# A recurrent layer's output behind all feed-forward chunks, the next layer's projections behind it, and chunk work between the steps of the recurrent chain

**Trace summary.** One profiled execution on the slowest core, in us unless ns is written; L12 is line 12 of the kernel. 1 busy time (PEld: TensorE's weight loads), 2 busy tenths in 40 slices (PEclk: granted clock), 3 DMA queues, 4 the chain that ended last, 5 costly groups with the idle time before them and its releaser, 6 DMA issues.

```text
span 1213.3 us, 22107 instructions
## 1 busy us (share of the span) xinstructions
PE 1106.9 (91%) x6833; PEld 934.7 (77%) x6833; DVE 827.2 (68%) x2280; ACT 605.2 (50%) x1422; POOL 544.0 (45%) x662
## 2 busy tenths in 40 slices
PE   5988796999899999998989999998899998999997
PEld 4867685777667779966767777996799997899995
DVE  4866657687988865658867876566766665665666
ACT  3436463521112345557747856555455554555552
POOL 6647573751446452235424426324353442444431
PEclk9999997999899999999999999999999999999999
DMA  7215123130004023422102163343011110110101
GB/s 247 89 53 205 29 65 109 57 122 20 1 8 182 1 93 117 136 69 60 34 17 45 43 238 102 117 131 105 28 43 35 43 35 27 37 42 26 52 0 35
DMA packets 48181, 87.81 MB, mean 72 GB/s; under 512 B 9505, under 2 KB 28321, under 8 KB 47521
## 3 DMA queue, kind: packets, MB, share of 16 engines
q1 hardware_dynamic: 41536, 72.98, 19.1%
q0 software_dynamic: 3968, 8.85, 2.5%
q10 hardware_dynamic: 2592, 4.92, 1.2%
HBM read 61.23 MB, written 19.20 MB: 66 GB/s over the span
## 4 chain that ended last, share of the span: by engine, by line
PE 63%; DVE 21%; ACT 8%; issue 4%; DMA 2%; POOL 2%; SPq 1%; DVEq 0%; POOLq 0%; ACTq 0%
PE ps L290 19%; PE ps L292 17%; PE ps L291 17%; DVE a_ptl L1918 4%; PE ps L1894 3%; DVE a_p L1853 2%; ACT a_pth L1910 2%; ACT a_p L1861 2%; PE ps L460 1%; DVE x L1607 1%; PE ps L941 1%; DMA rg_wf<-in_rglru 1%; DVE xl L454 1%; DVE x L1122 1%; PE ps L960 1%
## 5 line engine op out<-in xcount | busy, mean ns | idle before, releaser
L1879 POOL TENSOR_SCALAR a_p<-a_p,small 128x128 f32<-128x128 f32 (+3 forms) x256 | 132.0, 532 | 219.9 <-DVE small L1870 219.8
L1861 ACT ACTIVATE a_p<-a_p,small 128x128 f32<-128x128 f32 (+3 forms) x256 | 141.6, 554 | 77.3 <-DVE small L1853 75.1
L1918 DVE TENSOR_TENSOR a_ptl<-ps,a_pth 128x384 fp32r<-128x384 f32 (+1 forms) x192 | 106.6, 596 | 61.7 <-ACT a_pth L1910 61.5
L290 PE MATMUL ps<-xh,wh 128*128 128x512 f32 x304 | 125.9, 414 | 9.2 <-DVE xl L454 8.1
L291 PE MATMUL ps<-xl,wh 128*128 128x512 f32 x304 | 122.7, 404 | 0.0
L292 PE MATMUL ps<-xh,wl 128*128 128x512 f32 x304 | 122.7, 404 | 0.0
L1910 ACT ACTIVATE a_pth<-ps 128x384 fp32r<-128x384 f32 (+1 forms) x192 | 90.3, 524 | 59.3 <-PE ps L1894 59.2
L1853 DVE CUSTOM_DVE_ANT_0 a_p<-ps,maskrow 128x128 f32<-128x128 f32 (+3 forms) x256 | 111.7, 483 | 4.8 <-PE ps L292 2.1
L402 POOL TENSOR_TENSOR rstd<-veps,nhalf 128x4 f32<-128x4 f32 x24 | 25.9, 1079 | 174.9 <-DVE veps L346 174.9
L494 POOL TENSOR_TENSOR wl<-raw,wh 128x256 fp32r<-128x256 f32 (+1 forms) x64 | 86.2, 1347 | 5.3
L1894 PE MATMUL ps<-ident,a_p 128*128 128x128 f32 x640 | 83.7, 277 | 5.2 <-DVE a_ptl L1918 2.2
(11 more groups left out here) (366 smaller groups left out, 3352.8 us busy)
## 6 DMA issues: line engine op xcount, KB each, us to landing
raw<-in_w SPq DMA_DIRECT2D x32, 384.0 KB, 3.2
raw<-in_qk SPq DMA_DIRECT2D x16, 512.0 KB, 3.5
raw<-moe_x SPq DMA_DIRECT2D x60, 128.0 KB, 2.3
moe_y<-m_y SPq DMA_DIRECT2D x60, 128.0 KB
m_raw<-in_ex SPq DMA_DIRECT2D x8, 608.0 KB, 7.5
m_a<-in_ex SPq DMA_DIRECT2D x8, 608.0 KB, 5.5
raw<-in_v SPq DMA_DIRECT2D x16, 256.0 KB
moe_x<-drh SPq DMA_DIRECT2D x8, 480.0 KB, 6.1
```

What stands on the lines that cost most here:

```text
L290: pe.matmul(o, l[0], r[0], start=start, stop=False, skip_group_check=True)
L1861: s.activation(p[:, par, P_AT[i]:P_AT[i + 1]], p[:, par, P_AT[i]:P_AT[i + 1]], ACT.Exp, bias=h_nmx[:, par, i:i + 1], scale=scale, accum_ou ...
L1879: g.tensor_scalar(pp, pp, h_inv[:, par, i:i + 1], 1.0, ALU.mult, ALU.mult).then_inc(sem("at_norm"), 1)
L1918: ins = v.tensor_tensor(dst, ps[:, bank, 0:cols], f32(hi), ALU.subtract)
```

**Starting point.**

| | before |
|---|---|
| median of 3 runs | 1217.06 us (1214.54 to 1221.54) |
| the profiled execution | 1215.54 us, span 1213.3 us |
| TensorE busy | 1106.9 us, 91% of the span |
| VectorE busy | 827.2 us, 68% |
| ScalarE busy | 605.2 us, 50% |
| GpSimd busy | 544.0 us, 45% |
| chain that ended last | TensorE 63%, VectorE 21%, ScalarE 8% |
| TensorE busy in 180 to 200 us | 13.12 of 20 us, granted clock 0.74 |
| TensorE busy in 160 to 180 us | 20.00 of 20 us, granted clock 1.00 |

**Computes.**

```python
x = x + 0.5 * ffn(layernorm(x))     # units 0 (batch 0), 1 (batch 1)
x = x + rglru(layernorm(x))         # units 2 (batch 0), 3 (batch 1)
x = x + 0.5 * ffn(layernorm(x))     # units 4 (batch 0), 5 (batch 1)

def ffn(x):                         # 256 -> 1024 -> 256
    return (silu(x @ w_gate.T) * (x @ w_up.T)) @ w_down.T

def rglru(x):
    xr, y = split(x @ W_xy.T)
    xc = causal_conv1d(xr)          # 4 taps
    gate_x, gate_a = sigmoid(blockdiag(xc, ig)), sigmoid(blockdiag(xc, ag))
    log_a = -8 * gate_a * softplus(a_param)
    norm_x = xc * gate_x * sqrt(-expm1(2 * log_a))
    h = scan(exp(log_a), norm_x)    # h[t] = a[t] * h[t-1] + norm_x[t]
    return (gelu(y) * h) @ W_resid.T
```

**Patch.** The recurrent output of unit 2 goes behind all eight chunks of unit 1; layer 3's x and y products go behind it, still ahead of unit 4. Layer 3's norm now comes ahead of unit 4's, so `LN_AT` and `NORM_ACT` lose their exchange of 3 and 4, and transposes 3 and 4 get banks 4 and 2. The chunk work of ScalarE is split in `silu` and `hi`, that of VectorE in `chunk_h` and `chunk_lo`, and these stand between steps of the recurrent chain. The softplus steps and the scatter addresses move from the end of unit 0 into unit 1, the recurrent weights' splits go one or two chunks later, and five scatters on GpSimd move into unit 4. The core of the diff:

```diff
-        LN_AT = {u: u for u in range(N_UNITS)} | {20: 19, 19: 20, 4: 3, 3: 4}
+        LN_AT = {u: u for u in range(N_UNITS)} | {20: 19, 19: 20}
...
-            return {1: 2, 14: 2, 18: 2, 19: 6}.get(u, 0)
+            return {1: 2, 3: 4, 4: 2, 14: 2, 18: 2, 19: 6}.get(u, 0)
...
+            if u == 1:
+                pe_ready(pe, 1)
+                gate_up(0)
+                gate_up(1)
+                gate_up(2)
+                pe.wait_ge(sem("d_cmb"), 3)
+                pe_T(pe, 2)
                 down(0)
-                pe_rg_x(pe, r)
+                down(1)
+                pe_rg_x(pe, 2)
+                pe_rg_y(pe, 2)
+                gate_up(3)
+                down(2)
+                pe_rg_gates(pe, 2, 0)
+                gate_up(4)
+                down(3)
+                pe_rg_gates(pe, 2, 1)
+                gate_up(5)
+                down(4)
+                gate_up(6)
+                gate_up(7)
+                down(5)
+                down(6)
+                down(7)
+                pe_rg_out(pe, 2)
+                pe_warm(pe, 14, 2)
+                pe_T(pe, 3)
+                pe_warm(pe, 8, 2)
+                pe_rg_x(pe, 3)
+                pe_T(pe, 4)
+                pe_rg_y(pe, 3)
+            elif u == 4:
+                pe_ready(pe, 4)
+                gate_up(0)
+                gate_up(1)
+                pe_rg_gates(pe, 3, 0)
+                down(0)
+                pe_rg_gates(pe, 3, 1)
                 gate_up(2)
                 down(1)
                 gate_up(3)
-                pe_rg_y(pe, r)
                 down(2)
                 gate_up(4)
+                gate_up(5)
                 down(3)
-                pe_rg_gates(pe, r, 0)
-                gate_up(5)
+                gate_up(6)
                 down(4)
-                pe_rg_gates(pe, r, 1)
-                gate_up(6)
+                pe_rg_out(pe, 3)
+                gate_up(7)
                 down(5)
-                gate_up(7)
-                pe_rg_out(pe, r)
                 down(6)
-                pe_warm(pe, 12, 2)
                 down(7)
-                pe_T(pe, 4 if u == 1 else 5)
-                pe_warm(pe, 12, 2)
+                pe_T(pe, 5)
+                pe_warm(pe, 10, 2)
...
+            if u == 1:
+                dve_stats(v, 2)
+                dve_combined(v)
+                dve_places(v)
                 chunk(0)
                 chunk(1)
...
+                chunk_h(2)
+                dve_softplus_rest(v)
+                chunk_lo(2)
...
+                dve_rg_in(v, 2)
+                chunk_h(5)
+                dve_rg_scan(v, 2, 0)
+                chunk_lo(5)
+                dve_rg_scan(v, 2, 1)
+                chunk_h(6)
+                dve_rg_gated(v, 2)
+                chunk_lo(6)
+                chunk(7)
+                dve_rg_gated_lo(v, 2)
+                dve_residual(v, 1, 0.5, ready)
+                dve_stats(v, 3)
+                dve_residual(v, 2, 1.0, [("rg_out", 1), ("rg_out", 2)], rg_o)
+                dve_stats(v, 4)
+                dve_T(v, 3)
+                dve_rg_pad(v, 3)
+                dve_rg_conv(v, 3, 0)
+                dve_T(v, 4)
...
-            if u == 0 and j == 7:
-                dve_softplus_rest(v)
...
-            if u == 0 and j == 0:
-                act_rg_weights(s, 2)
-                act_rg_weights(s, 3)
+            if u == 0 and j <= 1:
+                act_rg_weights(s, 2 * j)
+                act_rg_weights(s, 2 * j + 1)
...
-            pool_scatter(g, range(6, 10))
+            pool_chunks(g, 4, 0, 0)
+            pool_ln(g, 3)
             pool_ln(g, 4)
-            pre(4)
-            pool_ln(g, 3)
+            pool_chunks(g, 4, 0, 1)
+            pool_scatter(g, range(6, 11))
...
-            act_rg_weights(s, 0)
-            act_rg_weights(s, 1)
```

More of the change, by code:

```diff
@@ L346, in dve_stats @@
             v.tensor_scalar(veps[:, b, :], mv[:, b, :, 1], EPS, None, ALU.add).then_inc(sem("ln_veps"), 1)
-        NORM_ACT = (1, 2, 4, 3, 5, 6, 7, 8, 11, 12, 13, 17, 20, 19)
+        NORM_ACT = (1, 2, 3, 4, 5, 6, 7, 8, 11, 12, 13, 17, 20, 19)
         def act_norm(s, u):
@@ L641, in act_router @@
             s.activation(ex, dl, ACT.Exp).then_inc(sem("rt_exp"), 1)
-        RG_OF = {1: 2, 4: 3}
         def pe_ffn(pe, u):
@@ L675, in down @@
                 last.then_inc(sem("w_used"), 1)
[L677 to L684, removed]
-                down(0)
-                pe_rg_x(pe, r)
+            if u == 1:
[5 more added lines that the diff above has]
+                pe_T(pe, 2)
+                down(0)
+                down(1)
[28 more added lines that the diff above has]
+                pe_rg_gates(pe, 3, 1)
                 gate_up(2)
@@ L689, in pe_ffn @@
                 gate_up(3)
-                pe_rg_y(pe, r)
                 down(2)
                 gate_up(4)
+                gate_up(5)
                 down(3)
-                pe_rg_gates(pe, r, 0)
-                gate_up(5)
+                gate_up(6)
                 down(4)
-                pe_rg_gates(pe, r, 1)
-                gate_up(6)
+                pe_rg_out(pe, 3)
+                gate_up(7)
                 down(5)
-                gate_up(7)
-                pe_rg_out(pe, r)
                 down(6)
-                pe_warm(pe, 12, 2)
                 down(7)
-                pe_T(pe, 4 if u == 1 else 5)
-                pe_warm(pe, 12, 2)
-            else:
+                pe_T(pe, 5)
+                pe_warm(pe, 10, 2)
+            else:
+                pe_ready(pe, u)
+                gate_up(0)
+                gate_up(1)
                 down(0)
@@ L721, in act_ffn, with silu @@
             f0, g0 = FFN_AT[u], RING0[u]
-            def chunk(j):
+            def silu(j):
                 p = j % 2
@@ L728, in chunk, with hi @@
                 s.activation(ffn_s[:, p, :], ps[:, 2 + p, :], ACT.Silu).then_inc(sem("ffn_silu"), 1)
+            def hi(j):
+                p = j % 2
                 s.wait_ge(sem("ffn_h"), f0 + 1 + j)
@@ L732, in chunk @@
                 s.activation(ffn_hh[:, p, :], ffn_hf[:, p, :], ACT.Copy).then_inc(sem("ffn_hi"), 1)
[L734 to L758, removed]
+            if u == 1:
+                silu(0)
+                act_norm(s, 2)
+                hi(0)
+                silu(1)
+                hi(1)
+                act_T(s, 2)
+                silu(2)
+                act_rg_x(s, 2)
+                hi(2)
+                act_rg_conv_hi(s, 2, 0)
+                act_rg_gelu(s, 2)
+                act_rg_conv_hi(s, 2, 1)
+                silu(3)
+                hi(3)
+                act_rg_sigmoids(s, 2, 0)
+                silu(4)
+                hi(4)
+                act_rg_sigmoids(s, 2, 1)
+                act_rg_decay(s, 2)
+                act_rg_roots(s, 2)
+                silu(5)
+                silu(6)
+                hi(5)
+                silu(7)
+                hi(6)
+                act_rg_gated_hi(s, 2)
+                hi(7)
+                act_norm(s, 3)
+                act_T(s, 3)
+                act_norm(s, 4)
+                act_rg_x(s, 3)
+                act_T(s, 4)
+                act_rg_conv_hi(s, 3, 0)
+                act_rg_gelu(s, 3)
+            elif u == 4:
+                silu(0)
+                act_rg_conv_hi(s, 3, 1)
+                hi(0)
+                silu(1)
+                hi(1)
+                act_rg_sigmoids(s, 3, 0)
+                act_rg_sigmoids(s, 3, 1)
+                silu(2)
+                hi(2)
+                act_rg_decay(s, 3)
+                act_rg_roots(s, 3)
+                silu(3)
+                silu(4)
+                hi(3)
+                silu(5)
+                hi(4)
+                act_rg_gated_hi(s, 3)
+                hi(5)
+                silu(6)
+                hi(6)
+                silu(7)
+                hi(7)
+                act_table(s)
+                act_norm(s, 5)
+                act_T(s, 5)
@@ L762, in act_ffn @@
                         act_norm(s, u + 1)
-                    chunk(j)
+                    silu(j)
+                    hi(j)
                     act_delta(s, u, j)
@@ L790, in dve_ffn @@
             ready = [("ffn_half", FFN_UNITS.index(u) + 1), ("w_used", g0 + CH0)]
[L791 to L795, removed]
+            if u == 1:
+                dve_stats(v, 2)
+                dve_combined(v)
+                dve_places(v)
                 chunk(0)
                 chunk(1)
-                dve_rg_pad(v, r)
-                dve_T(v, r)
-                dve_rg_conv(v, r, 0)
-                chunk(2)
[L802 to L813, removed]
+                dve_rg_pad(v, 2)
+                dve_T(v, 2)
+                chunk_h(2)
+                dve_softplus_rest(v)
+                chunk_lo(2)
+                dve_rg_conv(v, 2, 0)
+                dve_rg_conv(v, 2, 1)
+                dve_rg_conv_lo(v, 2, 0)
+                dve_rg_conv_lo(v, 2, 1)
+                chunk(3)
```

(80 more changed lines are left out.)

**Predicted.** TensorE between two layers was taken as the bound, idle at recurrent scalar chains and the next layer's norm; four places gave 24.5 us, less 2.5 for engines falling behind, so 22 us: 1195 us, range 1183 to 1208.

**Effect.** Change in run time: -0.45%.

The changed kernel takes 1212.45 us (median of 9 runs, 1210.08 to 1213.98) against 1215.73 us before, measured again beside it: a ratio of 0.9955, 95% interval 0.9938 to 0.9972. That is about 3.3 us faster, where 22 were forecast; the time lies above the forecast range of 1183 to 1208 us.

The account below looks back on a forecast made before the run.

Parts of the forecast that it names:

- Unit 4, 12 us expected: Unit 4: nearly 20 us of chunk matmuls behind the gates, three chunks covering residual and norm; 6 us left lost, 12 gained.
- 2.5 us, taken off for VectorE and GpSimd falling behind: Deduction from the 24.5 us of summed gains, for VectorE and GpSimd falling behind: 2.5 us, leaving 22 us.
- The second half of the same step: Unit 4: nearly 20 us of chunk matmuls stand behind the gates, within the 12 us gain; 6 us left lost.
- The strongest rival: GpSimd's five scatters ahead of unit 4's third chunk delay its weights and unit 5's table: 1225 us; slower given 0.04.
- The passage from unit 0 to unit 1: Softplus steps and scatter addresses move behind, covered by unit 1's first chunks: 4.5 us gained.
- Unit 1, 3 us expected from its new order: Unit 1: all chunks ahead of the output, but longer chain and layer 3's norm exposed; 13 to 14 lost, 3 gained.
- 4 us from a third chunk ahead of unit 2's transpose and no lone transpose of unit 3 in unit 4: One more chunk ahead of layer 2's transpose, and no lone layer 3 transpose in unit 4: 4 us together.
- The first silu: ScalarE no longer waits for the recurrent weights before the first silu: 1 us gained.

**Why the prediction was wrong.**

The direction was right and the size was not: 3.3 us came of the 22 forecast. The main cause of the 18.7 us that are missing is the order of TensorE's list in unit 4 against the two slots of split weights. With nothing but that list alternated again, the kernel took 1203.59 us (ratio 0.9879 to the kernel before, 0.9955 with the change as it was), so about 9 us, half of what is missing, went there.

**Unit 4, 12 us expected, 5.2 lost: the step that failed.** The prediction said that unit 3's gates now start after the first chunks of unit 4, so that nearly 20 us of chunk matmuls stand behind them and cover the recurrent chain. It counted matmuls as filler without asking when they may start. A `gate_up` needs weights that GpSimd has split, and GpSimd may split the down half of chunk j only when `down(j-2)` has freed the slot, ahead of the gate half of chunk j+1. The new list puts `gate_up(5)` ahead of `down(3)` and `gate_up(6)` right behind it, and so leaves the 5.7 us of GpSimd's work between the two uncovered: TensorE waited 12.1 us for split weights in unit 4, once for 5.85, and ran at a granted clock of 0.63 behind that wait. The prediction's only term for this was 2.5 us, taken off for VectorE and GpSimd falling behind. With the `down` put back between, no wait for GpSimd of over 1 us was left in the unit and it took 54.65 us instead of 64.31.

**The chain, taken for short.** The second half of the same step was that the chain fits under those 20 us. In the kernel before, unit 4's chain took 13.4 us from the end of the last gate product to the start of the output (175.75 to 189.19 by TensorE's timeline). With chunk work and the ternary weights of layer 3 woven in, 23.2 us passed from the last gates (150.28) to the end of the gated product (173.5). With the list alternated and ten scatters left out, TensorE still waited 5.45 us for the low half of a chunk that stands in this chain, and the kernel's median was no faster (0.9879 again). With the list alternated and that chunk moved ahead of the chain, the wait slid to the next chunk (5.87 us), and unit 4 took 55.61 us against 54.65, at the same time (0.9878). One of the additions is a table load. Between the last gates and the gated product ScalarE had two of 1.28 us before, ahead of the decay and of the roots; a third, for the silu behind the roots, came in between:

```profile
155.87 1.28 ACT L1573 ACT_TABLE_LOAD   x1
...
160.12 1.28 ACT L1581 ACT_TABLE_LOAD   x1
...
163.10 1.28 ACT L754 ACT_TABLE_LOAD   x1
```

The Trainium skill, "ScalarE: Activation LUTs", section "Table sets: the hidden batching unit", says that exponent and square root lie in different table sets and that one should finish all calls of one set before changing; the trace agrees, as the decay's exponent and the roots behind it each begin with a load. The same section of the Trainium skill has about 2.7 us for a load; here each took 1.28 us, and the measurement decides.

**The strongest rival, half right.** The prediction named five scatters on GpSimd, ahead of unit 4's third chunk, as the way to a slower end, 1225 us. That is 8 us above the kernel before, and no term of the prediction gives it. The engine was the right one and the cause was not: `gate_up(2)`, the third chunk's product, waited 0.57 us, and with all ten scatters of unit 4 left out the kernel took 1208.48 us, 3 to 4 us less. With the list alternated as well, leaving them out did not change the median (1204.04 against 1203.59 us), though unit 4 was 2.5 us shorter in the profiled execution. Each scatter has to land before the next is issued, and the five in a row started 2.4 to 3.7 us apart; from issue to landing the sixteen scatters of the kernel took 3.3 us (median). The Trainium skill, "DMA: Bandwidth & Descriptors", section "Anatomy of one DMA — SWDGE (gpsimd) path", puts the fixed cost of a transfer of this path at about 2 us, most of it the receipt of the last write. The measured 3.3 us are longer, and count here.

**The passage from unit 0 to unit 1, 4.5 us expected, 2.7 seen.** VectorE's softplus and address steps did leave the path: from unit 1's transpose to its first product 5.28 us passed before and 2.61 after. But that transpose, which feeds the low half, starts at 66.5 us (66.7 before), and the last down pass of unit 0, behind it, fills TensorE to 68.94, so unit 1 could not start at 67.5. With these steps moved alone in the kernel before, the time did not change (ratio 1.0000, 0.9980 to 1.0021): of the 2.81 us at the start of unit 1, 1.20 were left at unit 2's output and 1.00 at the start of unit 5. TensorE waited 2.97 us at unit 2's transpose, 0.87 before.

**Unit 1, 3 us expected from its new order, and 4 us from a third chunk ahead of unit 2's transpose and no lone transpose of unit 3 in unit 4; 5.3 seen of the 7.** The wait ahead of the output went (6.4 us before, none after), and the third chunk filled the gap ahead of the transpose. Against them, 2.51 us of waiting came up ahead of unit 2's gates, and `gate_up(7)` behind `gate_up(6)` has the same fault as in unit 4 and waited 3.25 us for split weights. That part was not tried alone.

**The first silu, 1 us expected, nothing shown.** It ran at 18.07 us instead of 20.37, but unit 1's transpose started at 66.50 us instead of 66.68. In the four other kernels with the same unit 0 this transpose started at 64.98 to 67.98 us, so 0.2 us says nothing.

In sum 2.85 + 5.3 - 5.2 = 3.0 us at the start of unit 5, near the 3.3 us by which the medians differ. Open is how the 8 us between the best of these kernels (1202.92, with the list alternated and the one chunk moved) and the forecast of 1195 us divide between the chain in unit 4, the 3.25 us in unit 1 and the over-sized passage.

**What to carry to other kernels.**

When waiting time is to be filled with work from elsewhere, write down for each filler item what has to be free and ready for it: here a two-slot buffer tied every product to the release two chunks back, and taking two products without the release between exposed a splitting step that had been hidden. Work woven into a serial chain lengthens it by its own time and by table changes, so count the chain as it will be, and compare it with the filler that does not depend on it. A stretch that starts earlier is a gain only if the next wait behind it moves too.

**What the runs showed of the hardware.**

A wait is paid for twice when TensorE's clock falls with it: behind 5.85 us of idle time one gate and up pass took 5.5 us, and behind 2.37 us another took 4.6, instead of 3.06. GpSimd's copy for the high half of a 256-column split took 0.40 to 0.44 us in five of the seven rows from 150 to 202 us, 0.84 in one and 1.68 us in the row at 172.69 us; the runs do not tell why.
